# A new order of loads, splits and masks in a four-layer kernel with adapters

### Which function is being tuned?

```python
x = x + (x @ w0.T + bias0 + (x @ A0[id0].T) @ B0[id0].T)      # layer 0
x = x + x @ w1[id1].T                                         # layer 1, a 512x512 weight per batch
y = sum(x * mask, over features) / length                     # layer 2: one number per token
x = x + x * sigmoid(conv5(y))[:, :, None]                     #   conv over tokens, 5 taps
x = x + (x @ w3.T + bias3 + scale[id3] * (x @ A3[id3].T) @ B3[id3].T)   # layer 3
```

### What does the change do?

- The second x chunk (features 128 to 255 of the first four batches) is a transfer of its own, cast and lowered whole; chunks 2 and 3 follow in one transfer, between the w0 chunks 2 and 3, which are now loaded apart. Before, chunks 1 to 3 came together, in two transfers of two batches each, and w0's chunks 2 and 3 in one.
- The products of the second chunk take all four batches at once (12 of 512 columns in place of 24 of 256).
- The eight ids of layer 0 are read in a row; all eight adapters of layer 0 are loaded before the w1 of batches 0 and 1, and split earlier on ScalarE and VectorE.
- On VectorE the band, the lengths and their reciprocal come after w3; the sum of x2 of batch b+1 stands otherwise, ahead of the second half of w1(2) for the first; both halves of a later w1 are lowered ahead of h.

```diff
-            for k in range(2):
-                load_x_chunks(1, C, PAIRS[k], x_rest_loaded[k])
-            sp.dma_start(half_of(w0_raw, 1), w0T[:, 2 * D:].rearrange("p (c n) -> p c n", c=2)).then_inc(w0_loaded[2], DMA)
+            load_x_chunks(1, 2, slice(0, GROUP), x_second_loaded)
+            load_chunk(w0_raw, w0T, 2, w0_loaded)
+            load_x_chunks(2, C, slice(0, GROUP), x_rest_loaded)
+            load_chunk(w0_raw, w0T, 3, w0_loaded)
...
-            for b in range(GROUP):
-                load_ab0(b)
-            load_w1(0)
-            for b in range(GROUP, B):
-                load_ab0(b)
-            load_w1(1)
+            which0 = [sp.value_load(ids[0:1, 0, b:b + 1], min_val=0, max_val=ab0.shape[0] - 1) for b in range(B)]
+            for b in range(B):
+                load_ab0(b, which0)
+            for b in range(2):
+                load_w1(b)
...
 ScalarE, the high parts:
-            raise_w0_first()
-            raise_w0(1)
-            raise_x_half()
+            for c in range(2):
+                raise_w0_halves(c)
+            raise_w0(2)
             for c in range(2, C):
                 raise_x(0, c)
-            for c in range(2, C):
-                raise_w0(c)
+            raise_w0(3)
...
+            for b in (4, 5):
+                raise_a0(b)
+                raise_b0(b)
             raise_h0(0)
-            for half in range(2):
-                raise_w1(0, half)
-            for b in range(GROUP, B):
+            for b in (6, 7):
                 raise_a0(b)
+                raise_b0(b)
             for oc in range(C):
                 raise_x1T(0, oc)
-            for b in range(GROUP, B):
-                raise_b0(b)
-            for half in range(2):
-                raise_w1(1, half)
+            for b in range(2):
+                for half in range(2):
+                    raise_w1(b, half)
...
-            for oc in range(2):
+            for oc in range(C):
                 raise_x1T(1, oc)
-            for half in range(2):
-                raise_w1(2, half)
             for b in range(B):
                 raise_x2T(b)
-                if 0 < b and b + 2 < B:
+                if b == 0:
+                    raise_w1(2, 0)
+                elif b + 2 < B:
                     raise_w1(b + 2, 1)
...
                 gate_rows(b)
                 raise_h3(b)
                 if b == 0:
-                    raise_x1T(1, 3)
+                    raise_w1(2, 1)
...
 VectorE, the low parts, from the adapters of layer 0 on (new order):
+            for b in (4, 5):
+                lower_a0(b)
+                lower_b0(b)
+            lower_h0(0)
+            for b in (6, 7):
+                lower_a0(b)
+                lower_b0(b)
+            for oc in range(C):
+                lower_x1T(0, oc)
+            for b in range(2):
+                for half in range(2):
+                    lower_w1(b, half)
+            lower_w3(0)
+            lower_h0(1)
+            for c in range(1, C):
+                lower_w3(c)
+            make_band()
             nc.vector.tensor_copy(length[:, :], length_int[:, :]).then_inc(length_ready, 1)
+            lower_x1T(1, 0)
             dve.wait_ge(length_ready, 1)
             nc.vector.reciprocal(inv_length[:, :], length[:, :]).then_inc(inv_length_ready, 1)
...
             sum_x2(0)
+            for b in range(B):
+                if 0 < b < B - 1:
                     result(b - 1, slice(0, D))
                 lower_x2T(b)
                 if b == B - 1:
                     result(b - 1, slice(0, D))
                 if b + 2 < B:
                     lower_w1(b + 2, 0)
+                if 0 < b and b + 2 < B:
+                    lower_w1(b + 2, 1)
+                lower_h3(b)
+                open_gate(b)
                 if b + 1 < B:
                     sum_x2(b + 1)
+                if b == 0:
+                    lower_w1(2, 1)
+                    lower_x1T(1, 1)
+                    lower_x1T(1, 2)
+                if b == 1:
+                    lower_x1T(1, 3)
...
 TensorE, the second chunk:
-                for k in range(2):
-                    rows = slice(2 * k * S, (2 * k + 2) * S)
-                    pe.wait_ge((x_half_hi_ready, x_hi_ready)[k], (3, 1)[k])
-                    for oc in range(C):
-                        nc.tensor.matmul(ps_l0[0][oc][:, rows], w0_hi[:, 1, oc * P:(oc + 1) * P], x_hi[0][:, 1, rows], start=False, stop=False)
...
+                pe.wait_ge(x_second_hi_ready, 1)
+                for ocs, ready in (((2, 3), w0_half_hi_ready), ((1, 0), w0_hi_ready)):
+                    pe.wait_ge(ready, 2)
+                    for oc in ocs:
+                        nc.tensor.matmul(ps_l0[0][oc][:, :], w0_hi[:, 1, oc * P:(oc + 1) * P], x_hi[0][:, 1, :], start=False, stop=False)
...
```

More of the change, by code:

```diff
@@ L89, in layers_kernel @@
         ps_x2T, ps_conv = bank[4], bank[4]
-        x_first_loaded, x_rest_loaded = sems("x_first_loaded", 2), sems("x_rest_loaded", 2)
+        x_first_loaded, x_rest_loaded = sems("x_first_loaded", 2), sem("x_rest_loaded")
+        x_second_loaded = sem("x_second_loaded")
         x_pair_loaded, w0_first_loaded = sems("x_pair_loaded", 2), sem("w0_first_loaded")
-        w0_loaded, w3_loaded = sems("w0_loaded", C - 1), sems("w3_loaded", C)
+        w0_loaded, w3_loaded = sems("w0_loaded", C), sems("w3_loaded", C)
         w1_loaded = [sems(f"w1_half_{k}_loaded", 4) for k in range(2)]
@@ L103, in layers_kernel @@
         x_half_hi_ready, x_half_lo_ready = sem("x_half_hi_ready"), sem("x_half_lo_ready")
-        w0_first_hi_ready, w0_first_lo_ready = sem("w0_first_hi_ready"), sem("w0_first_lo_ready")
+        w0_half_hi_ready, w0_half_lo_ready = sem("w0_half_hi_ready"), sem("w0_half_lo_ready")
+        x_second_hi_ready = sem("x_second_hi_ready")
         x_hi_ready, x_lo_ready = sem("x_hi_ready"), sem("x_lo_ready")
@@ L154, in load_x_chunks, with load_ab0 @@
                              xT[batches, :, first * S:end * S].rearrange("b p n -> p b n")).then_inc(loaded, DMA)
-            def load_ab0(b):
-                which = sp.value_load(ids[0:1, 0, b:b + 1], min_val=0, max_val=ab0.shape[0] - 1)
+            def load_ab0(b, which):
                 if b == 4:
-                    sp.wait_ge(x_half_lo_ready, 4)
-                    sp.wait_ge(x_lo_ready, 2)
+                    sp.wait_ge(x_half_lo_ready, 2)
+                    sp.wait_ge(x_lo_ready, C - 1)
                 if b == 5:
                     sp.wait_ge(w0_lo_ready, C)
-                sp.dma_start(ab0_raw[b], ab0[bass.ds(which, 1), :, :].rearrange("b p n -> (b p) n")).then_inc(ab0_loaded[b], DMA)
+                sp.dma_start(ab0_raw[b], ab0[bass.ds(which[b], 1), :, :].rearrange("b p n -> (b p) n")).then_inc(ab0_loaded[b], DMA)
             def load_ab3(b):
@@ L174, in load_w1 @@
                 if b == 1:
-                    sp.wait_ge(x_lo_ready, 2 + C)
+                    sp.wait_ge(x_lo_ready, 2 * C - 1)
                 if b == 2:
@@ L189, in _ @@
             sp.dma_start(w0_raw[:, 0, HALVES[1]], w0T[:, HALVES[1]]).then_inc(w0_first_loaded, DMA)
-            load_x_chunks(0, 1, PAIRS[0], x_first_loaded[0])
-            load_x_chunks(0, 1, PAIRS[1], x_first_loaded[1])
+            for k in range(2):
+                load_x_chunks(0, 1, PAIRS[k], x_first_loaded[k])
             sp.dma_start(w0_raw[:, 0, HALVES[0]], w0T[:, HALVES[0]]).then_inc(w0_loaded[0], DMA)
             load_chunk(w0_raw, w0T, 1, w0_loaded)
-            for k in range(2):
-                load_x_chunks(1, C, PAIRS[k], x_rest_loaded[k])
-            sp.dma_start(half_of(w0_raw, 1), w0T[:, 2 * D:].rearrange("p (c n) -> p c n", c=2)).then_inc(w0_loaded[2], DMA)
+            load_x_chunks(1, 2, slice(0, GROUP), x_second_loaded)
+            load_chunk(w0_raw, w0T, 2, w0_loaded)
+            load_x_chunks(2, C, slice(0, GROUP), x_rest_loaded)
+            load_chunk(w0_raw, w0T, 3, w0_loaded)
             for k in range(2):
@@ L269, in _ @@
             for c in range(C):
-                add_identity(w0_raw, c, w0_loaded[min(c, 2)], w0_plus_i)
+                add_identity(w0_raw, c, w0_loaded[c], w0_plus_i)
             pool.dma_start(conv_taps[:, :], conv_w.partition_broadcast(P)).then_inc(taps_and_lengths_loaded, DMA)
@@ L290, in _ @@
         def _(act):
-            def raise_x_half():
-                act.wait_ge(x_rest_loaded[1], DMA)
-                nc.scalar.copy(by_batch(x_hi[0], 1)[:, PAIRS[1], :], x_chunk(0, 1)[:, PAIRS[1], :]).then_inc(x_hi_ready, 1)
             def raise_x(g, c):
                 if g == 0 and c == 2:
-                    act.wait_ge(x_rest_loaded[0], DMA)
+                    act.wait_ge(x_rest_loaded, DMA)
                 if g == 1 and c == 0:
@@ L306, in raise_w0, with raise_w0_halves @@
                 nc.scalar.copy(w0_hi[:, c, :], w0_raw[:, c, :]).then_inc(w0_hi_ready, 1)
[L308 to L313, removed]
+            def raise_w0_halves(c):
+                act.wait_ge((w0_first_loaded, w0_loaded[1])[c], DMA)
```

(98 more changed lines are left out.)

6 lines of the change are left out of this document (removed).

### What does the profiler show before the change?

The page is one execution under the profiler, slowest core; times in us unless marked ns, Lnnn a source line. Parts: engine busy times, 40 slices in busy tenths (PEclk is TensorE's granted clock), DMA queues, the critical chain, the costliest instruction groups (busy, mean ns, idle before and its releaser), DMA issues. The chain is left out here.

```text
span 96.4 us, 1712 instructions
## 1 busy us (share of the span) xinstructions
PE 90.0 (93%) x529; PEld 75.6 (78%) x529; DVE 71.1 (74%) x122; ACT 54.5 (57%) x100; POOL 53.5 (56%) x66
## 2 busy tenths in 40 slices
PE   5995999999999999899999999999998999999950
PEld 4794978888888888688888888888886888888820
DVE  0434969996999939999996966999389998534430
ACT  6112769805999974948667458541786643244200
POOL 2021491070288989328999963702699999705000
PEclk9999999999999999999999999999999999999996
DMA  1969999999960698993007830079998042200203
GB/s 43 232 184 402 389 399 401 260 388 399 391 228 10 156 336 225 417 401 132 7 19 211 314 130 0 24 202 308 383 333 319 0 138 94 109 7 0 109 0 109
DMA packets 8942, 19.78 MB, mean 205 GB/s; under 512 B 998, under 2 KB 2534, under 8 KB 8934
## 3 DMA queue, kind: packets, MB, share of 16 engines
q1 hardware_dynamic: 8688, 19.54, 57.9%
q0 software_dynamic: 96, 0.01, 1.0%
q10 hardware_dynamic: 150, 0.13, 0.4%
HBM read 17.58 MB, written 2.10 MB: 204 GB/s over the span
## 5 line engine op out<-in xcount | busy, mean ns | idle before, releaser
L443 DVE TENSOR_TENSOR w_lo<-w_raw,w_hi 128x1024 fp32r<-128x1024 f32 (+2 forms) x17 | 18.1, 1076 | 1.3 <-ACT w_hi L313 0.7
L443 DVE TENSOR_TENSOR x_lo<-x_raw,x_hi 128x1024 fp32r<-128x1024 f32 (+2 forms) x18 | 16.1, 916 | 0.9 <-ACT x_hi L302 0.6
L255 POOL TENSOR_TENSOR b_cat<-ab_raw,b_cat 32x512 fp32r<-32x512 f32 x8 | 13.1, 1641 | 4.8 <-ACT b_cat L340 4.8
L261 POOL TENSOR_TENSOR w_raw<-w_raw,identity_halo 128x256 f32<-128x256 f32 x8 | 8.9, 1127 | 8.1 <-DMA w_raw<-w1T_dram 8.0
L261 POOL TENSOR_TENSOR x_raw<-x_raw,identity_halo 128x256 f32<-128x256 f32 x8 | 7.1, 895 | 11.2 <-DMA x_raw<-w1T_dram 11.2
L234 POOL TENSOR_TENSOR w_raw<-w_raw,identity_halo 128x128 f32<-128x128 f32 x8 | 8.1, 1020 | 9.0 <-DMA w_raw<-w0T_dram 8.4
L760 PE MATMUL bank<-w_hi,x2T_hi 128*128 128x512 f32 x32 | 13.0, 405 | 0.0
L761 PE MATMUL bank<-w_lo,x2T_hi 128*128 128x512 f32 x32 | 12.6, 394 | 0.0
L327 ACT CAST x_hi<-x_raw 128x1024 fp32r<-128x1024 f32 x8 | 8.2, 1055 | 2.3 <-POOL x_raw L261 2.3
L376 ACT CAST x2T_hi<-bank 128x512 fp32r<-128x512 f32 x8 | 4.7, 586 | 7.5 <-PE bank L740 7.5
L327 ACT CAST w_hi<-w_raw 128x1024 fp32r<-128x1024 f32 x8 | 8.3, 1050 | 0.9 <-POOL w_raw L261 0.9
(11 more groups left out here) (111 smaller groups left out, 227.0 us busy)
## 6 DMA issues: line engine op xcount, KB each, us to landing
w_raw<-w1T_dram SPq DMA_DIRECT2D x8, 512.0 KB, 8.3
x_raw<-w1T_dram SPq DMA_DIRECT2D x8, 512.0 KB, 4.9
ab_raw<-ab_dram SPq DMA_DIRECT2D x8, 288.5 KB, 5.4
out_dram<-w_raw SPq DMA_DIRECT2D x7, 256.0 KB, 2.0
w_raw<-ab_dram SPq DMA_DIRECT2D x6, 288.0 KB, 7.4
x_raw<-xT_dram SPq DMA_DIRECT2D x2, 512.0 KB, 8.0
w_raw<-w3T_dram SPq DMA_DIRECT2D x4, 256.0 KB, 8.5
x_raw<-xT_dram SPq DMA_DIRECT2D x2, 384.0 KB, 5.7
```

Source lines behind the costliest of these rows:

```text
L255: nc.gpsimd.tensor_tensor(b_lo, ab3_raw[0:G, b % 2, B_COLS], b_lo.bitcast(F32), ALU.subtract).then_inc(b3_lo_ready, 1)
L261: nc.gpsimd.tensor_tensor(d, d, identity.unsqueeze(1).broadcast_to([P, 2, P]), ALU.add).then_inc(w1_plus_i, 1)
L443: return nc.vector.tensor_tensor(out_, full, hi.bitcast(F32), ALU.subtract)
```

### How fast was the old version?

| what | value |
|---|---|
| median of three runs | 98.9 us (98.16 to 98.96) |
| the profiled execution | 98.18 us, span 96.4 us |
| TensorE matmul / weight load busy | 90.0 us (93%) / 75.6 us |
| VectorE / ScalarE / GpSimd busy | 71.1 / 54.5 / 53.5 us |
| granted TensorE clock, mean | 0.991 |
| DMA | 19.78 MB, about 0.4 MB per us where it is busiest |

### What was expected?

The prediction took TensorE, busy 93% of the span, to bound the kernel. Of about 0.55 us gained by the third chunk 0.4 survives; with 0.26 from the closing wait, about 0.7 us: 98.2 us, range 97.4 to 99.1.

### What happened to the run time?

The edit cost 3.0% of the run time.

The changed kernel took 102.5 us (median of four, 101.31 to 105.01) beside 98.53 us for the kernel before: a ratio of 1.0299, 95% interval 1.0223 to 1.0375, so about 3% slower. Ratios here leave out executions over 1.5% above the fastest of their kernel, while medians hold all. The profiled execution took 101.88 us, its span 100.1 us.

What follows compares the result with a forecast made beforehand.

Steps and rivals of the forecast that it cites:

- The gain at the front: Start of TensorE's third x chunk: about 0.55 us earlier, of which 0.4 us survives past the first transposes.
- an earlier second chunk: Second x chunk's arrival: 256 KB in place of 384 saves about 0.3 us, a wider cast gives 0.2 back; 0.1 us.
- wide products: Second x chunk's products on TensorE: twelve full-width in 2.88 us replace 24 half-width in 3.14; 0.26 us.
- a wait that was to vanish: TensorE's wait before the third x chunk: 0.19 us should go, since chunk 2 needs less data.
- act on queues with time to spare: Loading queues: the reads of ids and the adapters ahead of w1 use spare time; no cost was put in the sum.
- x1T's column "near 40.4 us": VectorE, ahead of the first transposes: the column ends near 40.4 us instead of 40.8, so 0.4 us survives.
- The closing wait: TensorE's wait at a layer-3 product at 74 us: 0.26 us should go with both w1 halves ahead of h.
- The way to the other side: VectorE's band late behind four w1 halves: transposes start 1.5 us later, about 100.2 us; slower by over 1% 0.14.

### Why was the prediction wrong?

The prediction was 98.2 us, faster than the 98.9 us then known by less than 1%; the kernel took 102.5 us, 3% more than the kernel before.

**The main cause.** TensorE waits for low parts that VectorE makes, and the change makes two of them late. It moves the band (the convolution's matrix) on VectorE's list from a place with idle time, ahead of h0 (the product of x with the adapters' A, which the low-rank addition needs), to right ahead of the x1T column (layer 0's result for the second group) that the first transposes wait for. And it makes everything behind the layer-0 adapters late by reading their eight ids before the first adapter is loaded. TensorE waited 3.07 us at the transposes (0.26 before) and 1.54 us at the low-rank addition (none before). With the column lowered ahead of the band and each id read just ahead of its load, the changed kernel took 98.58 us, a ratio of 1.0057 (1.0003 to 1.0111) to the kernel before; with the column ahead of the band alone 100.31 us, with the ids read one by one alone 101.53 us. The band's move by itself, made in the kernel before, cost 1.8% (101.0 us, 1.0101 to 1.0267).

**The gain at the front came, but not by the terms of the sum.** The prediction had about 0.55 us by the third chunk: 0.1 from an earlier second chunk, 0.26 from wide products and 0.19 from a wait that was to vanish. In the changed kernel the third chunk started at 11.57 in place of 12.36 us, 0.79 us earlier. The twelve wide products took 3.01 us (8.38 to 11.39) where 2.88 were forecast and 3.14 stood before, so they gave half of their term. The wait ahead of the third chunk stayed, at 0.18 us. The second chunk started 0.65 us earlier (8.38 in place of 9.03) and made up for both, which is partly luck: the start of that chunk varies from 8.28 to 9.02 us in the traces with the new loads. The gain itself is firm: the third chunk started at 11.51 to 11.87 us in all seven of them, and at 12.36 to 12.50 in the three with the old loads.

**The step that failed first: the reads of ids "act on queues with time to spare".** The queue had time over the whole, but not at that place. The first adapter was issued at 11.85 us in place of 7.25. With each id read just ahead of its load it went out at 7.91 us: seven reads more cost 3.94 us, 0.56 us each. In the changed kernel VectorE idled 2.71 + 0.47 us for adapters, and TensorE waited 1.54 us for h0. The other half of that sentence, the adapters ahead of w1, made no wait of its own in that trace: from h0 to the column VectorE ran without a gap. With the column ahead of the band, the ids in a row cost 1.7 us of time (100.31 against 98.58 us). In the kernel before, the same reads alone made no difference that can be measured (98.94 us, ratio 0.9968 to 1.0057), though four of its eleven executions, which that ratio leaves out, took 100.05 us or more; why the others bear the reads is not shown.

**The step that failed by size: x1T's column "near 40.4 us".** The prediction saw that the band and two more w3 chunks come ahead of the column, and set against them one w1 half that leaves, and idle time. But no w1 half leaves: all four halves of the first two batches stand ahead of the column in either order, and one took 1.21 us in the kernel before. The size was wrong even without the reads in a row: with each id read just ahead of its load the column ended at 42.47 us (41.72 + 0.75). The largest single growth there is the band's: it was taken at the 2.05 us that it had at 20.5 us in the kernel before, and behind w3 it took 3.33 us (38.20 to 41.53), with GpSimd busy for nearly all of it. Its first step alone rose from 0.27 to 1.31 us. In the changed kernel itself the band took 2.56 us (41.60 to 44.16). With the band's move made alone, GpSimd idle, it took 1.75 us (40.27 to 42.02). VectorE also came to the adapters later, since the second half of x arrived later: its transfers were issued at 5.21 us in place of 4.66, and ScalarE began its casts at 14.88 us with the ids read one by one and at 13.68 before. In the traces with the new loads these casts began at 14.31 to 14.88 us, in those with the old at 13.61 to 14.27, so not all of it is owed to the change. With the reads in a row the column ended at 45.1 us.

**The closing wait.** The 0.26 us at the layer-3 product, which was to go with both w1 halves ahead of h, did go; that the new place of the w1 halves is the reason was not tried by itself. Beside 4.6 us of waits at the two other places it doesn't matter.

**The way to the other side was the right one.** The prediction named a late band, behind four w1 halves, that delays the transposes by 1.5 us, and gave slower by over 1% a chance of 0.14. With each id read just ahead of its load the transposes came 1.65 us later (42.62 against 40.97 us), close to that. In the changed kernel they came 4.27 us later (45.24 us), because the late adapters added to the late band. The two were judged one at a time; both act on one in-order list, where delays add up.

### What carries over to other kernels?

Before an operation is moved on an engine's list, look where its old place had idle time and which wait ends next behind its new place: work that filled 2.25 us of free time can become 2.25 us of waiting elsewhere. What is hoisted in front of a chain of loads delays the first of them by all of it, even where it makes the later ones closer together. Take an operation's duration from a stretch in which the same neighbours run, not from another place on the list.

### What did the runs show of the hardware?

Reading one id on the loading queue takes about 0.56 us: three issues take 2.55 us with a read ahead of each, where they start 1.10 us apart, and 1.41 us without, where they start 0.54 us apart.

Some of VectorE's operations took longer while GpSimd worked. With each id read just ahead of its load, the three w3 chunks behind h0 took 2.79 us between 35.49 and 38.28, 0.93 us each, where a single one took 0.69 us at 41.41 us in the kernel before, with GpSimd idle. The first step of the band took 1.31 us, against 0.28 us with GpSimd idle (the band's move made alone); but in the kernel before it took 0.27 us at 20.50 us with GpSimd at work, so it does not stretch each time. x1T's column and h0, which read one input from the accumulator banks, kept their 0.75 and 0.69 us in each trace. The timeline of GpSimd in that kernel over this stretch:

```profile
35.49 2.23 POOL L263 TENSOR_TENSOR x_raw<-x_raw,identity_halo 128x256 f32<-128x256 f32 x2
37.69 1.73 POOL L257 TENSOR_TENSOR b_cat<-ab_raw,b_cat 32x512 fp32r<-32x512 f32 x1
39.38 1.27 POOL L263 TENSOR_TENSOR w_raw<-w_raw,identity_halo 128x256 f32<-128x256 f32 x2
```

The Trainium skill's page "GPSIMD Engine Reference", section 1 (Specifications), states that GpSimd shares its SBUF interfaces with VectorE, with contention for VectorE's instructions that have two SBUF inputs or run in a 2-port mode. The w3 chunks, which have two such inputs, agree with it: three of them took 2.79 us here in place of about 2.1 (3 x 0.69), while the column and h0, with one input in SBUF and one in PSUM, did not stretch. That this sharing is the cause was not tried by itself.

TensorE's granted clock can fall after a wait that the kernel itself makes. With each id read just ahead of its load it went to 0.50, the lower of its two levels (1.2 GHz), after 2.50 us of idle time, and that cost up to 1.7 us more; its mean was 0.964 to 0.980 in all four executions, where the kernel before had 0.992 to 1.000 in thirteen. After the 3.07 us of the changed kernel's profiled execution it stayed at 1.00, while two other executions of that kernel had 0.978 and 0.981. The length of the wait does not decide it: the clock also fell after 1.22 us (the reads in a row alone, an execution of 102.02 us) and after 3.97 us (the band put back ahead of h0), and it stayed at 1.00 after 2.25 us (the band's move alone). So a wait may cost more than its length; in which executions it does is not settled here.
